# Cross-attention on one core: the denominators' two sums joined on VectorE, one set multiplied behind the first round on TensorE

## The chip, the cores and the metric

The kernel runs on one core of a Trainium2 chip. The metric is the device time of one execution in microseconds (us). Engines are named as in the profile: PE (TensorE), DVE (VectorE), ACT (ScalarE), POOL (GpSimd) and SP (SyncE, which issues most transfers).

## The reference, cut to what matters

Three blocks follow each other, each added to `x`: a cross-attention of 2 x 512 queries over 2 x 8192 context rows, a self-attention with gates, and a quantised feed-forward. The change lies in the first one:

```python
def _L0_xattn_ref(x, context, Wq, bq, Wk, bk, Wv, bv, Wo, bo):
    q = x @ Wq.T + bq                       # 16 heads of 32
    k = context @ Wk.T + bk
    v = context @ Wv.T + bv
    ...
    attn = jnp.einsum('bihd,bjhd->bhij', q, k) * SCALE
    attn = jax.nn.softmax(attn, axis=-1)
    out = jnp.einsum('bhij,bjhd->bihd', attn, v)
    out = out.reshape(B, NQ, IN_DIM)
    return out @ Wo.T + bo
...
x = x + _L0_xattn_ref(_layernorm(x, axis=-1), ctx_768, ...)
x = x + _L0_attn_ref(_layernorm(x, axis=-1), ...)
x = x + _L0_ffn_ref(_layernorm(x, axis=-1), ...)
```

The softmax divides, for each query and head, by the sum of all 8192 exponentials. How that sum is put together is what the change touches.

## The kernel before, in words

Keys, values and queries are projected ahead and lie in memory. `attend` then works through 8 groups (`BG`: 2 batches times 4 sets of 4 heads). The queries of a group are 512 columns. A group has 16 chunks of 512 keys; two chunks are a round, so a group has 8 rounds (`ROUNDS`). A round has 16 units: a unit is 128 keys and a pair of heads, and its exponentials are a tile of 128x1024 in `pr`.

For each unit TensorE makes the scores (L719, into one of three PSUM buffers `sps`), ScalarE their exponentials (L806), and TensorE multiplies them with the values (L732), adding up in `ops`. TensorE runs three units of scores ahead; the order of scores and values within a round is written by hand in `BURSTS`, pairs of (units of scores made, units of values taken).

The denominators need the sum of the exponentials over all keys. For units 0 to 13 of a round VectorE adds them up in `total` (L843 copies the first two, L846 adds the others); for units 14 and 15 a transfer that GpSimd issues once a round adds them into `last_total` (L699, which begins afresh in each group's first round). `gathered` counts that transfer's landings, `summed` VectorE's adds. When a group is over, `finish_sums` multiplies both sums with a matrix of ones (L744), which adds them up over the 128 partitions and leaves each denominator in all 32 rows of its head, in the bank `ops` that the group's output has left: ScalarE has copied the output to `ot` (L794, `o_copied`). Then `den_done` rises, VectorE takes reciprocals in four quarters (L823, one a round, in place of `total`), multiplies `ot` by them (L827) and adds the bias of the values (L832).

All this is done inside the next group: `finish_sums` of the group before stands in the first round behind the burst that brings the values taken to `FINISH` = 10 units, and `divide` behind unit 13 of rounds 0 to 5. The last group has no successor, so its sums are multiplied and divided behind the loop.

SyncE loads in program order: at the start of a group the next group's queries (`load_queries`, L639 and L642), then chunk by chunk the keys in two halves of three transfers each (L651, counted by `k_loaded`) and the values (L655). The scores of the first unit of a half chunk wait for its `k_loaded`. A buffer of exponentials is used again when its values are taken and its sum is made (the waits ahead of L806).

Of the kernel before, what the change touches and what calls it, by code (L numbers as in the profile page):

```python
# [33 lines left out]
PAIRS = J // 2  # L34
# [524 lines left out]
def attend(nc, qh_d, ql_d, kh_d, kl_d, v_d, shift_h_d, shift_l_d, ot, bvT, ones, projection):  # L559
# [6 lines left out]
    with ExitStack() as ctx:  # L566
        m = Stage(nc, ctx, "a")
# [11 lines left out]
        total = m.sb("total", [P, 2, J, T])  # L579
        last_total = m.sb("last_total", [P, J, T])  # L580
# [8 lines left out]
        s_done, exp_done, pv_done, summed = m.sem("s_done"), m.sem("exp_done"), m.sem("pv_done"), m.sem("summed")  # L589
        o_copied, den_done, den_inverted, divided = (  # L590
            m.sem("o_copied"), m.sem("den_done"), m.sem("den_inverted"), m.sem("divided"))

        gathered = m.sem("gathered")
        QUARTERS = 4

        PV_CREDIT = 2 * UNITS
        SUM_CREDIT = BY_DMA

        FINISH = 10

        BURSTS = ((3, 2), (3, 2), (2, 2), (3, 4), (3, 4), (2, 2))
        SUMS = BY_DMA

        def place(u):

            return 2 * PLACES[u // 2] + u % 2
# [16 lines left out]
        ROUNDS = NCH // 2  # L623
# [6 lines left out]
        def is_group(n, k):  # L630

            return isinstance(n, int) and n == k

        with nc.Block() as block:
# [45 lines left out]
            @block.gpsimd  # L680
            def _(pool):
                pool.memset(ones[:, :], 1.0).then_inc(ones_set, 1)
                for s in range(2):
                    pool.wait_ge(ones_set, s + 1)
                    pool.memset(ks[3 * HD:ROWS, s, :, :].bitcast(F32), 1.0).then_inc(ones_set, 1)
                pool.wait_ge(ones_set, 3)
                projection.add_bias(pool)
                for n in range(BG):
                    for i in range(ROUNDS):
                        at = n * ROUNDS + i  # L690
                        if at == BG * ROUNDS - 1:

                            break
                        pool.wait_ge(exp_done, (at + 1) * (2 * UNITS))
                        if i:
                            pool.wait_ge(gathered, at * 16)
                        elif n:
                            pool.wait_ge(den_done, n)
                        pool.dma_start(last_total[:, :, :].rearrange("p j t -> p (j t)"),  # L699
                                       pr[:, NP - 2:NP, :, :].rearrange("p u e t -> p (u e t)"),  # L700
                                       accum_op=ALU.add if i else ALU.bypass).then_inc(gathered, 16)
                pool.wait_ge(gathered, (BG * ROUNDS - 1) * 16)

            @block.tensor
            def _(pe):
# [30 lines left out]
                def finish_sums(n, r):  # L736

                    last = int(is_group(n, BG - 1))
                    pe.wait_ge(summed, (n + 1) * (ROUNDS * SUMS) + last * (2 * UNITS - BY_DMA) + SUM_CREDIT)
                    pe.wait_ge(gathered, ((n + 1) * ROUNDS - last) * 16)  # L740
                    pe.wait_ge(o_copied, n + 1)
                    for opens, part in ((True, total[:, r, :, :]), (False, last_total)):
                        for j in range(J):
                            mm = pe.matmul(o_ps[r][j * HD:(j + 1) * HD, :], ones[:, 0:HD], part[:, j, :],  # L744
                                           start=opens, stop=False, skip_group_check=True)
                    mm.then_inc(den_done, 1)

                def two_chunks(n, r, i, loads, q_loads, following, first=False):
# [12 lines left out]
                    for made, taken in BURSTS:  # L761
# [10 lines left out]
                        u += taken  # L772
                        if first and not is_group(n, 0) and u == FINISH:
                            finish_sums(n - 1, 1 - r)
# [11 lines left out]

                every_group(pe, group)
                finish_sums(BG - 1, 1)

            @block.scalar  # L790
# [21 lines left out]
            @block.vector  # L812
            def _(dve):
                dve.sem_inc(summed, SUM_CREDIT)

                def divide(n, r, i, tile):

                    inv = total[:, r, 0, :]
                    if i < QUARTERS and tile == 6:
                        part = slice(i * (T // QUARTERS), (i + 1) * (T // QUARTERS))  # L820
                        if i == 0:
                            dve.wait_ge(den_done, n + 1)
                        dve.reciprocal(inv[:, part], o_ps[r][:, part]).then_inc(den_inverted, 1)  # L823
                    if i == QUARTERS and tile == 6:
                        dve.wait_ge(o_copied, n + 1)
                        dve.wait_ge(den_inverted, (n + 1) * QUARTERS)
                        dve.tensor_tensor(ot[:, n, :], ot[:, n, :], inv, ALU.mult).then_inc(divided, 1)  # L827
                    if i == QUARTERS + 1 and tile == 6:
                        if n == 0:
                            dve.wait_ge(bv_loaded, 16)  # L830
                        dve.wait_ge(divided, n + 1)
                        dve.tensor_scalar(ot[:, n, :], ot[:, n, :], bv[:, n % G:n % G + 1], None, ALU.add)  # L832

                for n in range(BG):
                    to = total[:, n % 2, :, :]
                    for i in range(ROUNDS):
                        at = n * ROUNDS + i
                        for u in range(2 * UNITS if at == BG * ROUNDS - 1 else BY_DMA):

                            part = to[:, u % PAIRS * 2:u % PAIRS * 2 + 2, :]  # L840
                            dve.wait_ge(exp_done, at * (2 * UNITS) + (u + 1))
                            if i == 0 and u < PAIRS:
                                dve.tensor_copy(part, pr[:, place(u), :, :]).then_inc(summed, 1)  # L843
                            else:
                                dve.wait_ge(summed, at * SUMS + (u - 1 + SUM_CREDIT))
                                dve.tensor_tensor(part, pr[:, place(u), :, :], part, ALU.add).then_inc(summed, 1)  # L846
                            if n and u % PAIRS:
                                divide(n - 1, (n - 1) % 2, i, u // PAIRS)
                for i in range(ROUNDS):
                    for tile in range(BY_DMA // PAIRS):  # L850
                        divide(BG - 1, 1, i, tile)
# [876 lines left out]
def build(nc, x, ctxT, wqT, bqT, wkT, bkT, wvT, bvT, woT, bo, w_q, w_k, w_v, g_q, g_k, w_o, b_o,  # L1728
# [9 lines left out]
    with ExitStack() as ctx:  # L1738
# [11 lines left out]
        with ExitStack() as inner:  # L1750
            n = Stage(nc, inner, "mid")
            ot = n.sb("ot", [P, BG, T])
            projection = Projection(x_sb, n.sb("w", [P, G, D]), n.sb("bias", [P, D]))
            projection.prepare(Stage(nc, inner, "o"), woT, bo)
            attend(nc, qh_d, ql_d, kh_d, kl_d, v_d, shift_h_d, shift_l_d, ot, bvT, ones, projection)

            nc.clear_and_free_semaphores(nc.allocated_since(stages_start))
            nc.all_engine_barrier()
            q_sb, k_sb, v_sb = n.sb("q", [P, NT, D]), n.sb("k", [P, NT, D]), n.sb("v", [P, NT, D])
            projection.begin(Stage(nc, inner, "oy"))  # L1760
            with ExitStack() as weights:
                rings = ([a[:, t:t + 2, :].rearrange("p t d -> p (t d)") for a in (q_sb, k_sb) for t in (4, 6)],
                         [ot[:, n:n + 2, :].rearrange("p n t -> p (n t)") for n in range(0, BG, 2)])
                quantiser = WeightQuantiser(Stage(nc, weights, "weights"), (w1T, w2T), ternary, ones, wmean, rings,
                                            (projection.y_done, NT))
                project_self(nc, x_sb, ident, projection, ot, w_q, w_k, w_v, gammaT, betaT, q_sb, k_sb, v_sb, quantiser)
            gT, gate = ot, n.sb("gate", [P, NT * NH])
            normalise_heads(nc, ident, g_q, g_k, q_sb, k_sb, parts_d, gate, gT, projection.w[:, 0, :])
            fT = n.sb("fT", [P, BG, T])
            projection.prepare(Stage(nc, inner, "p"), w_o, b_o)  # L1770
            attend_self(nc, parts_d, v_sb, gate, gT, fT, projection)
            projection.begin(Stage(nc, inner, "py"))
            add_projection(nc, projection, fT, "py")
# [37 lines left out]
```

## Time and profile before

| | |
|---|---|
| median of 3 runs | 2556.24 us (2551.46, 2556.24, 2557.47) |
| the profiled execution | 2552.16 us, its span 2550.3 us |
| busy, of the span | PE 2338.6 us (92%), DVE 2264.0 (89%), ACT 1971.8 (77%), POOL 304.1 (12%) |
| L846, VectorE's adds | 882 instructions, 1014.3 us busy |
| L806, exponentials | 1024 instructions, 966.1 us busy |
| L719, scores; L732, values | 593.3 and 520.4 us busy |

The span is the time from the first to the last instruction of the profiled execution; its own time also holds what lies around it, here 1.9 us. A busy share is an average over stages with different limits. Matmuls overlap each other, so the sums of single lines can exceed what the engine as a whole was busy. An fp32 matmul (L732, L744) leaves two records, so its counts are twice its instructions; the scores (L719) leave one.

### The profile page before, as it was taken

The page shows a single profiled execution, that of the slowest core. Times are in us where ns is not written, and L with a number is a line of the kernel's source. Part 1 is how long each engine was busy: PE and PEld are TensorE (multiplying, and loading weights), DVE is VectorE, ACT ScalarE, POOL GpSimd, SP SyncE. Part 2 cuts the span into 40 slices and gives each one's busy share as a digit, 9 for nine tenths or more (in the row PEclk, how much of TensorE's full clock was granted, in tenths as well). Part 3 has the DMA queues.
Part 4 walks back from the last instruction along what each step waited for, and adds up shares of the span by engine and source line. Part 5 has one row for each costly group of instructions (what it writes and reads, how often), then busy time and mean ns, then how long its engine had stood idle before and what let it go on. Part 6 is the DMA issues. An engine that isn't in the chain of part 4 may idle for free. (4 is left out here: it accounts for less than half of the span.)

```text
span 2550.3 us, 39092 instructions
## 1 busy us (share of the span) xinstructions
PE 2338.6 (92%) x12103; PEld 1183.5 (46%) x12103; DVE 2264.0 (89%) x2235; ACT 1971.8 (77%) x2205; POOL 304.1 (12%) x317
## 2 busy tenths in 40 slices
PE   6999999979999995899999999999999998839696
PEld 3655555545555552344444444444444444723272
DVE  3799999999999998899999999999999997770487
ACT  3788888868888885798989898989999883348274
POOL 1112221222221210300000000000000002001000
PEclk9999999989999996999999999999999999969898
DMA  5334333424333431888888889897888773557000
GB/s 189 124 128 165 127 136 125 166 80 157 140 132 127 157 115 61 207 192 192 197 194 193 194 190 206 185 206 182 198 194 191 183 161 128 186 181 170 1 1 33
DMA packets 222846, 388.43 MB, mean 152 GB/s; under 512 B 22928, under 2 KB 121488, under 8 KB 213648
## 3 DMA queue, kind: packets, MB, share of 16 engines
q1 hardware_dynamic: 213680, 321.26, 42.7%
q0 software_dynamic: 9072, 66.06, 13.5%
q8 instruction: 41, 0.67, 0.1%
q14 instruction: 53, 0.43, 0.1%
HBM read 205.71 MB, written 115.47 MB: 126 GB/s over the span
## 5 line engine op out<-in xcount | busy, mean ns | idle before, releaser
L806 ACT ACTIVATE a_pr<-a_sps 128x1024 f32<-128x1024 f32 x1024 | 966.1, 1039 | 130.2 <-PE a_sps L719 128.0
L846 DVE TENSOR_TENSOR a_total<-a_pr,a_total 128x1024 f32<-128x1024 f32 x882 | 1014.3, 1227 | 17.6 <-ACT a_pr L806 17.6
L383 ACT ACTIVATE c_copied<-c_sps 128x1024 bf16<-128x1024 f32 x640 | 634.8, 1024 | 162.8 <-PE c_sps L442 149.5
L719 PE MATMUL a_sps<-a_qs,a_ks 98*128 98x512 f32 x2048 | 593.3, 419 | 17.3 <-DMA a_ks<-keys_low 12.9
L719 PEld LDWEIGHTS a_sps<-a_qs,a_ks 98*128 98x128 f32 x2048 | 349.8, 188 | 416.1 <-ACT a_pr L806 345.4
L732 PE MATMUL a_ops<-a_pr,a_v 128*32 128x512 f32 x4096 | 520.4, 603 | 0.0
L480 DVE TENSOR_REDUCE c_direct<-c_sps 128x2 f32<-128x1024 f32 x384 | 460.2, 1219 | 23.9 <-PE c_sps L442 23.3
L489 DVE TENSOR_TENSOR c_top<-c_copied,c_top 128x2048 bf16<-128x2048 bf16 x300 | 364.8, 1217 | 0.7 <-ACT c_copied L383 0.7
L416 PE MATMUL c_pps<-context_parts,context_wk 128*128 128x512 f32 x1152 | 336.0, 419 | 20.4 <-DVE c_kl L474 14.0
L422 PE MATMUL c_pps<-context_wv,context_parts 128*128 128x512 f32 x1152 | 336.2, 419 | 0.0
L442 PE MATMUL c_sps<-c_kh,context_qh 32*128 32x512 f32 x2048 | 293.1, 504 | 27.8 <-DVE c_direct L480 24.8
L416 PEld LDWEIGHTS c_pps<-context_parts,context_wk 128*128 128x128 f32 x1152 | 198.3, 189 | 115.0 <-issue 52.1
L422 PEld LDWEIGHTS c_pps<-context_wv,context_parts 128*128 128x128 f32 x1152 | 198.4, 189 | 90.6 <-issue 61.1
L442 PEld LDWEIGHTS c_sps<-c_kh,context_qh 32*128 32x128 f32 x2048 | 120.7, 184 | 223.2 <-issue 152.5
L732 PEld LDWEIGHTS a_ops<-a_pr,a_v 128*32 128x32 f32 x4096 | 93.9, 108 | 217.0 <-issue 155.2
L699 POOL DMA_DIRECT2D a_last_total<-a_pr x63 | 51.8, 822 | 985.4 <-ACT a_pr L806 985.4
L125 POOL TENSOR_TENSOR context_parts<-context_cx,context_parts 128x512 fp32r<-128x512 f32 x90 | 115.4, 1282 | 327.2 <-DVE c_top L489 298.6
L474 DVE SCALAR_TENSOR_TENSOR c_kl<-c_pps,c_bk,c_kh 128x512 fp32r<-128x512 f32 x128 | 95.4, 746 | 19.6 <-ACT c_kh L371 19.6
L371 ACT ACTIVATE c_kh<-c_pps,c_bk 128x512 fp32r<-128x512 f32 x128 | 87.3, 682 | 13.7 <-PE c_pps L416 13.7
L1478 ACT ACTIVATE r_res<-r_s,r_bias 128x1024 f32<-128x1024 f32 x64 | 68.2, 1111 | 23.6 <-PE r_s L1443 23.4
L120 POOL TENSOR_TENSOR context_parts<-context_cx,c_one 128x512 fp32r<-128x512 f32 x30 | 36.6, 1219 | 358.1 <-DVE c_top L489 316.0
L375 ACT ACTIVATE c_vs<-c_pps 128x512 f32<-128x512 f32 x128 | 75.9, 593 | 4.2 <-PE c_pps L422 4.2
(195 smaller groups left out, 1335.5 us busy)
## 6 DMA issues: line engine op xcount, KB each, us to landing
a_ks<-keys_high SPq DMA_DIRECT2D x512, 128.0 KB, 3.7
a_last_total<-a_pr POOLq DMA_DIRECT2D x63, 1024.0 KB, 8.3
keys_high<-c_kh SPq DMA_DIRECT2D x32, 1024.0 KB, 4.4
keys_low<-c_kl SPq DMA_DIRECT2D x32, 1024.0 KB, 6.7
values<-c_vs SPq DMA_DIRECT2D x32, 1024.0 KB, 8.0
a_ks<-keys_low SPq DMA_DIRECT2D x256, 128.0 KB, 4.1
a_v<-values SPq DMA_DIRECT2D x128, 256.0 KB, 4.5
context_cx<-in_context SPq DMA_DIRECT2D x32, 768.0 KB, 4.2
```

The lines of the kernel that those rows point to most:

```text
L125: pool.tensor_tensor(self.parts[1][:, s, k, :], self.cx[:, s, k, :], self.parts[0][:, s, k, :].bitcast(F32), ALU.subtract).then_inc(self.l ...
L383: act.activation(copied[:, a // 2 % 2, a % 2, :], s_ps[SLOTS[s * NS + n]][:, :, :].rearrange("p e k -> p (e k)"), ACT.Copy).then_inc(s_cop ...
L416: last = pe.matmul(p_ps[0][:, :], wk[wp][:, k, t * P:(t + 1) * P], cxp[cp][:, s, k, :], start=first, stop=final)
L422: last = pe.matmul(p_ps[1][:, :], cxp[cp][:, s, k, t * P:(t + 1) * P], wv[wp][:, k, :], start=first, stop=final)
L442: last = pe.matmul(s_ps[SLOTS[s * NS + n]][:, e, :], qh[rows, b * G + g, q * P:(q + 1) * P], kh[rows, s, g, :], start=True, stop=True)
L474: dve.scalar_tensor_tensor(out=kl[:, s, u, :], in0=p_ps[0][:, :], scalar=bk[:, u:u + 1], in1=kh[:, s, u, :].bitcast(F32), op0=ALU.add, op1 ...
L480: dve.tensor_reduce(direct[:, s, d, :], s_ps[SLOTS[s * NS + n]][:, :, :], AX.X, ALU.max).then_inc(s_reduced, 1)
L489: dve.tensor_tensor(to, unit, to, ALU.max).then_inc(merged, 1)
L719: last = pe.matmul(s_ps[SLOTS[u]][:, e, :], ks[:, s, j, t * P:(t + 1) * P], qs[:, r, j, :], start=True, stop=True)
L732: last = pe.matmul(o_ps[r][rows, :], v[:, s, t, rows], pr[:, place(u), e, :], start=opens, stop=False, skip_group_check=True)
L806: act.activation(pr[:, place(u), :, :], s_ps[SLOTS[u]][:, :, :], ACT.Exp).then_inc(exp_done, 1)
L846: dve.tensor_tensor(part, pr[:, place(u), :, :], part, ALU.add).then_inc(summed, 1)
```

## The change

The diff raises `FINISH` from 10 to 16, so that `finish_sums` stands behind the first round's last values. Behind unit 11 of that round VectorE waits for the last transferred sums and adds `last_total` to its own `total` of the group before (128x2048, one instruction), and counts `joined`. `finish_sums` waits for that and multiplies one set of four matmuls; only for the last group it multiplies both sets as before. GpSimd's first transfer of a group waits for `joined` in place of `den_done`. `divide` is called with the round before, so that all its steps come a round later.

```diff
@@ -590,13 +590,13 @@
         o_copied, den_done, den_inverted, divided = (
             m.sem("o_copied"), m.sem("den_done"), m.sem("den_inverted"), m.sem("divided"))
 
-        gathered = m.sem("gathered")
+        gathered, joined = m.sem("gathered"), m.sem("joined")
         QUARTERS = 4
 
         PV_CREDIT = 2 * UNITS
         SUM_CREDIT = BY_DMA
 
-        FINISH = 10
+        FINISH, JOINED = 16, 11
 
         BURSTS = ((3, 2), (3, 2), (2, 2), (3, 4), (3, 4), (2, 2))
         SUMS = BY_DMA
@@ -695,7 +695,7 @@
                         if i:
                             pool.wait_ge(gathered, at * 16)
                         elif n:
-                            pool.wait_ge(den_done, n)
+                            pool.wait_ge(joined, n)
                         pool.dma_start(last_total[:, :, :].rearrange("p j t -> p (j t)"),
                                        pr[:, NP - 2:NP, :, :].rearrange("p u e t -> p (u e t)"),
                                        accum_op=ALU.add if i else ALU.bypass).then_inc(gathered, 16)
@@ -739,7 +739,12 @@
                     pe.wait_ge(summed, (n + 1) * (ROUNDS * SUMS) + last * (2 * UNITS - BY_DMA) + SUM_CREDIT)
                     pe.wait_ge(gathered, ((n + 1) * ROUNDS - last) * 16)
                     pe.wait_ge(o_copied, n + 1)
-                    for opens, part in ((True, total[:, r, :, :]), (False, last_total)):
+                    parts = ((True, total[:, r, :, :]), (False, last_total))
+                    if not last:
+
+                        pe.wait_ge(joined, n + 1)
+                        parts = parts[:1]
+                    for opens, part in parts:
                         for j in range(J):
                             mm = pe.matmul(o_ps[r][j * HD:(j + 1) * HD, :], ones[:, 0:HD], part[:, j, :],
                                            start=opens, stop=False, skip_group_check=True)
@@ -816,7 +821,7 @@
                 def divide(n, r, i, tile):
 
                     inv = total[:, r, 0, :]
-                    if i < QUARTERS and tile == 6:
+                    if 0 <= i < QUARTERS and tile == 6:
                         part = slice(i * (T // QUARTERS), (i + 1) * (T // QUARTERS))
                         if i == 0:
                             dve.wait_ge(den_done, n + 1)
@@ -844,8 +849,13 @@
                             else:
                                 dve.wait_ge(summed, at * SUMS + (u - 1 + SUM_CREDIT))
                                 dve.tensor_tensor(part, pr[:, place(u), :, :], part, ALU.add).then_inc(summed, 1)
+                            if n and i == 0 and u == JOINED:
+                                dve.wait_ge(gathered, n * ROUNDS * 16)
+                                dve.wait_ge(summed, n * ROUNDS * SUMS + SUM_CREDIT)
+                                before = total[:, (n - 1) % 2, :, :]
+                                dve.tensor_tensor(before, last_total[:, :, :], before, ALU.add).then_inc(joined, 1)
                             if n and u % PAIRS:
-                                divide(n - 1, (n - 1) % 2, i, u // PAIRS)
+                                divide(n - 1, (n - 1) % 2, i - 1, u // PAIRS)
                 for i in range(ROUNDS):
                     for tile in range(BY_DMA // PAIRS):
                         divide(BG - 1, 1, i, tile)
```

On TensorE, in the first round of a group (`a_sps` are the scores, `a_ops` the outputs and denominators, `a_pr` the exponentials), the program before has two sets behind the values of four units:

```order
L732 MATMUL a_ops<-a_pr,a_v 32x512 x8
L744 MATMUL a_ops<-a_total,all_ones 32x512 x4
L744 MATMUL a_ops<-a_last_total,all_ones 32x512 x4
L719 MATMUL a_sps<-a_qs,a_ks 128x512 x6
L732 MATMUL a_ops<-a_pr,a_v 32x512 x8
L719 MATMUL a_sps<-a_qs,a_ks 128x512 x4
L732 MATMUL a_ops<-a_pr,a_v 32x512 x4
L782 UNCONDITIONAL_BRANCH
```

The changed program has one set, ahead of the branch into the loop over the other rounds:

```order
L732 MATMUL a_ops<-a_pr,a_v 32x512 x8
L719 MATMUL a_sps<-a_qs,a_ks 128x512 x6
L732 MATMUL a_ops<-a_pr,a_v 32x512 x8
L719 MATMUL a_sps<-a_qs,a_ks 128x512 x4
L732 MATMUL a_ops<-a_pr,a_v 32x512 x4
L749 MATMUL a_ops<-a_total,all_ones 32x512 x4
L787 UNCONDITIONAL_BRANCH
```

The scores of three units (L719 x6), the values of four (L732 x8), the scores of two and the values of two moved ahead of the denominators' matmuls.

On VectorE, from the start of the second group on, with what each instruction waits for (`a_pr` are the exponentials, `mid_ot` the outputs), before:

```order
L843 COPY a_total<-a_pr 128x1024 [waits a_exp_done] x2
L846 TENSOR_TENSOR a_total<-a_pr,a_total 128x1024 [waits a_summed,a_exp_done] x12
L823 RECIPROCAL a_total<-a_ops 128x128 [waits a_den_done]
L846 TENSOR_TENSOR a_total<-a_pr,a_total 128x1024 [waits a_summed,a_exp_done] x14
L823 RECIPROCAL a_total<-a_ops 128x128
```

And in the changed program:

```order
L848 COPY a_total<-a_pr 128x1024 [waits a_exp_done] x2
L851 TENSOR_TENSOR a_total<-a_pr,a_total 128x1024 [waits a_summed,a_exp_done] x10
L856 TENSOR_TENSOR a_total<-a_last_total,a_total 128x2048 [waits a_summed,a_gathered]
L851 TENSOR_TENSOR a_total<-a_pr,a_total 128x1024 [waits a_summed,a_exp_done] x16
L828 RECIPROCAL a_total<-a_ops 128x128 [waits a_den_done]
```

The add of 128x2048 came in two adds ahead of the first round's end, and the first reciprocal moved behind the second round's adds (two of the first round and fourteen of the second).

## Rows read from the trace of the kernel before

**Rows 1.** Windows: busy time by engine in the second group, clock, DMA share, GB/s
```profile
core 0: us, PE busy (x) PEld busy (x) DVE busy (x) ACT busy (x) POOL busy (x), PEclk, DMA share, GB/s
1161.90:1296.60 134.70, 134.17 (x789) 55.95 (x786) 131.58 (x119) 121.60 (x130) 6.93 (x9) 1.00 0.86 194
```

**Rows 2.** Timeline of GpSimd around the second group's start; transfers by line
```profile
start us, us, engine line op out<-in xcount [idle before <-releaser]
1161.71 0.86 POOL L699 DMA_DIRECT2D a_last_total<-a_pr  x1 [15.64 <-ACT a_pr L806]
1180.70 0.56 POOL L699 DMA_DIRECT2D a_last_total<-a_pr  x1 [18.13 <-ACT a_pr L806]
1197.19 0.86 POOL L699 DMA_DIRECT2D a_last_total<-a_pr  x1 [15.93 <-ACT a_pr L806]
...
a_last_total<-a_pr POOLq DMA_DIRECT2D x63, 1024.0 KB, 8.3
```

**Rows 3.** Timeline of TensorE's matmuls, first and second round of that group
```profile
1174.13 1.92 PE L732 MATMUL a_ops<-a_pr,a_v 128*32 128x512 f32 x16
1175.87 1.04 PE L744 MATMUL a_ops<-a_total,all_ones 128*32 128x512 f32 x8
1176.72 1.04 PE L744 MATMUL a_ops<-a_last_total,all_ones 128*32 128x512 f32 x8
1177.70 1.65 PE L719 MATMUL a_sps<-a_qs,a_ks 98*128 98x512 f32 x6
...
1183.27 0.96 PE L719 MATMUL a_sps<-a_qs,a_ks 98*128 98x512 f32 x3
...
1192.33 1.92 PE L732 MATMUL a_ops<-a_pr,a_v 128*32 128x512 f32 x16
1194.18 1.65 PE L719 MATMUL a_sps<-a_qs,a_ks 98*128 98x512 f32 x6
```

**Rows 4.** Timeline of VectorE in the same two rounds
```profile
1163.98 0.69 DVE L843 COPY a_total<-a_pr 128x1024 f32<-128x1024 f32 x1 [0.63 <-ACT a_pr L806]
1165.99 13.71 DVE L846 TENSOR_TENSOR a_total<-a_pr,a_total 128x1024 f32<-128x1024 f32 x12 [1.32 <-ACT a_pr L806]
1179.62 0.95 DVE L823 RECIPROCAL a_total<-a_ops 128x128 f32<-128x128 f32 x1
1181.36 1.23 DVE L846 TENSOR_TENSOR a_total<-a_pr,a_total 128x1024 f32<-128x1024 f32 x1 [0.78 <-ACT a_pr L806]
1182.97 1.22 DVE L846 TENSOR_TENSOR a_total<-a_pr,a_total 128x1024 f32<-128x1024 f32 x1 [0.39 <-ACT a_pr L806]
...
1197.74 0.95 DVE L823 RECIPROCAL a_total<-a_ops 128x128 f32<-128x128 f32 x1
1198.60 3.43 DVE L846 TENSOR_TENSOR a_total<-a_pr,a_total 128x1024 f32<-128x1024 f32 x3
```

**Rows 5.** A line's instructions: ns shortest/median/longest, first and last start in us
```profile
L1318 DVE TENSOR_TENSOR mid_k<-mid_k,h_root x2: 2284/2288/2291, 2242.5 to 2244.7; 128x2048 f32<-128x2048 f32 x2
```

**Rows 6.** Timelines of VectorE and TensorE at the end of the attention
```profile
2093.52 11.44 DVE L846 TENSOR_TENSOR a_total<-a_pr,a_total 128x1024 f32<-128x1024 f32 x10
...
2105.02 1.06 PE L744 MATMUL a_ops<-a_total,all_ones 128*32 128x512 f32 x8 [2.06 <-DVE a_total L846]
```

**Rows 7.** SyncE's issues, and the key half's times to landing, first and sixth boundary
```profile
1170.28 0.83 SPq L651 DMA_DIRECT2D a_ks<-keys_high  x2
1171.20 0.38 SPq L651 DMA_DIRECT2D a_ks<-keys_low  x1
...
DMA to landing us min/median/max: 5.0/5.1/6.5
...
1842.26 0.38 SPq L651 DMA_DIRECT2D a_ks<-keys_low  x1
...
DMA to landing us min/median/max: 5.4/5.6/5.9
```

**Rows 8.** The same for the first group, and TensorE's wait there
```profile
1029.80 0.38 SPq L651 DMA_DIRECT2D a_ks<-keys_low  x1
...
DMA to landing us min/median/max: 10.1/10.2/11.7
...
1041.66 0.76 PE L719 MATMUL a_sps<-a_qs,a_ks 98*128 98x512 f32 x2 [1.44 <-DMA a_ks<-keys_low]
```

**Rows 9.** ScalarE's waits for VectorE in the attention: us in total, times, longest
```profile
ACT a_pr L806 <- DVE a_total L846: 0.7, 1, 0.7
```

## The prediction

> **What bounds the kernel now.** The change lies in the attention stage alone, so I read that stage. First the windows by group [rows 1]: in the group from 1161.90 to 1296.60 us TensorE is busy 134.17 of 134.70 us, VectorE 131.58, ScalarE 121.60, at a granted clock of 1.00, the 2.4 GHz level. A busy TensorE is a modelled quantity, so the second view is the round's length, read from GpSimd's transfer, which is issued when the sixteenth exponential of a round is done [rows 2]: 16.49 us between 1180.70 and 1197.19, but 18.99 between 1161.71 and 1180.70, the first round of a group. The other rounds of a group are within 0.02 us of 16.48 whether VectorE has a reciprocal in them or not; so TensorE's own sequence sets the round, and VectorE stays behind it without holding it.
>
> The third view is TensorE's timeline [rows 3]. In an ordinary round the matmuls of four value units (L732, 1192.33) are followed by scores (1194.18) after 1.85 us. In the first round the same step takes from 1174.13 to 1177.70, 3.57 us: the eight matmuls of L744 cost 1.72. The other 0.79 of the 2.51 us by which that round is longer lies ahead of them (ScalarE's copy of the previous output), and the change leaves it alone.
>
> The fourth view is VectorE [rows 4]. From 1165.99 twelve adds run back to back to 1179.62, 1.136 us each. It waits 0.63 and 1.32 us at the start of the first round and again for two exponentials at the start of the second; elsewhere it has no idle time. At the end of the stage [rows 6] its ten last adds run to 2104.96, and TensorE waits 2.06 us for them before L744. So inside the stage TensorE sets the pace, and at its end VectorE does. That split decides what the change is worth.
>
> **What the change does, part by part.**
>
> *Four matmuls fewer at each of seven group boundaries.* Half of 1.72 us is 0.86 (the two sets start 0.85 apart, 1175.87 and 1176.72). TensorE gains 7 x 0.86 = 6.0 us, if nothing else becomes late.
>
> *The remaining four stand behind the round's last values.* They then lie ahead of the scores that started at 1183.27, and the scores that stood behind L744 (1177.70) come 1.72 us earlier in their round. That burst is units 14, 15 and 16; unit 16 is the first of the next round and waits for the first half of the next keys (`k_loaded`). What is late next is therefore that transfer. It is issued by SyncE behind the loading of the next group's queries, and both stand where they stood. The half's last transfer is issued at 1171.20 and takes 6.5 us, so it is there at 1177.7 [rows 7]. Unit 16 is the fifth of the six matmuls from 1177.70, so it ran at about 1178.7 and will be asked for at 1177.0. Worked out alike at the six boundaries that load queries (there the last transfer was issued at 1171.20, 1304.98, 1439.85, 1573.61, 1707.96 and 1842.26 and took 6.5, 6.2, 6.3, 7.0, 6.6 and 5.9; the first and last are shown), the half comes after the new time by 0.72, -0.13, 0.47, 0.60, 0.22 and -0.52 us. The trace has one such stall: in the first group, where no L744 stands between, the half was issued at 1029.80, took 11.7 us, and the unit ran at 1041.66 after 1.44 us of waiting [rows 8], 0.16 after the landing; with an estimated 0.08 for a weight load that is no longer hidden I add 0.24 to each. The stalls are 0.96, 0.11, 0.71, 0.84, 0.46 and 0, together 3.1 us. The bounds are 0 (every half in time) and 1.7 at each of the six, as in the first group.
>
> So TensorE gains 6 x 0.86 - 3.1 = 2.1 us up to the last boundary.
>
> *The add of 128x2048 on VectorE.* Its nearest row is L1318, a tensor-tensor operation of that size in fp32: 2.29 us long, and its two instructions start 2.2 apart [rows 5]. Two of the stage's adds would take 2 x 1.136 = 2.27. I take 2.20, between 2.13 (two spacings less a fixed part of 0.14, an estimate) and 2.45 (two full L846 of 1.22). The Trainium skill, page "VectorE: DVE Perf Modes", section "The perf-mode tier table", speaks against giving VectorE this work: an fp32 `tensor_tensor` is held to one element a cycle, with 2293 ns at 2048 elements, where a copy has a faster mode. By that figure instead of the row's spacing the sum below would be 0.1 us worse.
>
> Does VectorE have room? Per group it now idles 0.63 + 1.32, and in the second round (1181.36 - 1179.62) - 0.86 = 0.88 and (1182.97 - 1181.36) - 1.14 = 0.47, the unhindered spacings being those of 1197.74 to 1198.60 and of the adds [rows 4]: together 3.3 us. Out of that come 2.20 for the add and 0.86 for the shorter group, less the stalls; 0.2 to 1.2 us are left. It still catches up at the start of every group, so the lag is not handed on. But it no longer catches up in the second round. In the last group this is paid at the end: from that group's third unit VectorE runs without a pause to its last add, with 2.20 us more work and 1.35 us (0.88 + 0.47) less idle time.
>
> *The new waits.* VectorE's wait for `gathered` stands ahead of two adds; the last transfer of a group is issued at 1161.71 and takes 8.3 us [rows 2], the wait is reached near 1177.3, so it costs nothing; without that cover it would hold VectorE up to the 1.9 us that TensorE has to spare. The sum is joined at 1165.99 + 10 x 1.136 + 2.3 = 1179.7, TensorE comes to its four matmuls at 1183.27 - 1.72 = 1181.5 or later. GpSimd's first transfer of the group waits for `joined` and for the round's exponentials, which end at about the same moment (1180.70 - 1.72 + 0.8); its result is wanted a round later. ScalarE waited for VectorE's sums once in the whole stage, for 0.7 us [rows 9]; VectorE's lag grows by at most 1.7 us, and eight exponentials, half of a 16.48 us round, lie between most sums and the next use of their place. The divisions a round later are the same eight instructions of VectorE, all inside the group, so they cost nothing.
>
> *The sum.* The stage ends with VectorE: -2.1 (its last group starts earlier) + 2.20 - 1.35 = **-1.2 us**. On the profiled execution's own 2552.16 us that is 2551.0. The three timed runs were 2551.46, 2556.24 and 2557.47, so the profiled one is near the fast end; from 2554.2, the middle of all four, the forecast is **2553.0 us**.
>
> **The rivals.**
>
> 1. *The keys are in time*, because the transfers shift too. Then TensorE gains 5.16 up to the last boundary and the sum is -5.16 + 2.20 - 1.35 = -4.3: 2549.9 us. For it: two of the six landings do no harm even now. Against it: the transfers that delay the keys are all issued ahead of the moved matmuls.
> 2. *VectorE's end is hidden*, or its add is cheaper than any row shows: the whole 6.0, 2548.2 us. Against it: the 2.06 us wait at the end [rows 6].
> 3. *VectorE becomes the bound* (slower). All its idle time, 6 x 1.95 at the starts and 7 x 1.35 in the second rounds, 21.1 us, is then filled, and seven adds cost 7 x J; the total is 7J - 21.1. It passes zero at J = 3.0 us and +7.7 at J = 4.1. For it: 131.6 of 134.7 us are busy already. Against it: 2.29 us in rows 5.
> 4. *Keys later still*: 1.7 us at six boundaries makes TensorE lose 5.0 instead of gaining 5.2; the sum is +5.9, 2560.1 us. Against it: it happened only at the start of the stage, where the first loads were still under way.
> 5. *Nothing moves*: the four matmuls were hidden anyway. Against it: the 1.72 us are visible seven times.
>
> **How the numbers follow.** A difference under 0.3% (7.7 us) is about what a measurement of this kernel cannot tell from none. Chances: forecast 0.58, first rival 0.18, second 0.06, third 0.05, fourth 0.08, fifth 0.05. All but the third, and part of the fourth with the spread of runs, stay within 7.7 us: faster 0.05, same 0.87, slower 0.08. The range runs from the second rival on the profiled execution's own time (2546) to the highest run with 1.5 us on it (2559).
>
> **What would show it.** In the profile after: L749 in seven groups with four matmuls (0.86 us), the first round 18.1 to 19.1 us instead of 18.99, TensorE waiting for `keys` at unit 16 in four or five boundaries, 0.1 to 1.0 us each; one 128x2048 add of about 2.29 us a group; VectorE without idle time in second rounds, and TensorE waiting 3 to 5 us for the last sums instead of 2.06. I am wrong if those key waits are missing, if the joined sum arrives after TensorE, or if ordinary rounds are no longer 16.48.

## The result, and the profile after

The changed kernel took 2548.88 us in the median (2547.46 to 2554.01, 20 runs), the kernel before on the same chip 2554.02 (2550.68 to 2557.47, 20 runs). The ratio is 0.9982 with a 95% interval of 0.9975 to 0.9989: 4.6 us less, between 2.8 and 6.4 (the medians lie 5.1 apart). That is faster by less than 0.3%, as forecast; but the forecast of -1.2 us lies outside that interval, and the first rival (-4.3) lies in it.

The group's window and GpSimd's rounds [rows 1, 2] have these counterparts. TensorE is idle for 0.96 us of the window instead of 0.53, VectorE is a little busier (the window in [rows 1] is 0.37 us longer than its group, which lasts 134.33):

```profile
core 0: us, PE busy (x) PEld busy (x) DVE busy (x) ACT busy (x) POOL busy (x), PEclk, DMA share, GB/s
1164.40:1298.57 134.17, 133.21 (x780) 55.49 (x776) 131.94 (x119) 121.23 (x130) 6.55 (x9) 1.00 0.86 194
```

GpSimd's first transfer of the group is released by VectorE's new add now, and the ordinary rounds are 16.48 us still (1216.06 to 1232.54):

```profile
1182.79 0.56 POOL L699 DMA_DIRECT2D a_last_total<-a_pr  x1 [17.63 <-DVE a_total L856]
...
1216.06 0.85 POOL L699 DMA_DIRECT2D a_last_total<-a_pr  x1 [15.61 <-ACT a_pr L811]
1232.54 0.85 POOL L699 DMA_DIRECT2D a_last_total<-a_pr  x1 [15.63 <-ACT a_pr L811]
```

TensorE's timeline at the first boundary, against [rows 3]: the values of four units are followed by scores at once, unit 16 (the last two matmuls of that burst) waits for its keys, and four matmuls of L749, eight records, stand behind the round's last values:

```profile
1176.73 1.92 PE L732 MATMUL a_ops<-a_pr,a_v 128*32 128x512 f32 x16
1178.59 1.20 PE L719 MATMUL a_sps<-a_qs,a_ks 98*128 98x512 f32 x4
1180.21 0.70 PE L719 MATMUL a_sps<-a_qs,a_ks 98*128 98x512 f32 x2 [0.43 <-DMA a_ks<-keys_low]
1180.85 1.92 PE L732 MATMUL a_ops<-a_pr,a_v 128*32 128x512 f32 x16
1182.70 1.20 PE L719 MATMUL a_sps<-a_qs,a_ks 98*128 98x512 f32 x4
1183.83 1.06 PE L732 MATMUL a_ops<-a_pr,a_v 128*32 128x512 f32 x8
1184.71 1.04 PE L749 MATMUL a_ops<-a_total,all_ones 128*32 128x512 f32 x8
1185.68 0.50 PE L719 MATMUL a_sps<-a_qs,a_ks 98*128 98x512 f32 x1
```

From the last values (1183.83) to the next scores (1185.68) it is 1.85 us; from values of two units to scores it is 0.99 without the denominators (1182.28 to 1183.27 in the trace before; the second start is in [rows 3]), so the set costs 0.86.

```profile
1182.28 1.06 PE L732 MATMUL a_ops<-a_pr,a_v 128*32 128x512 f32 x8
```

VectorE's timeline in the same rounds, against [rows 4]: the idle time at the start of the first round is there still (0.89 and 1.32 us; in the groups after this one 0.9 to 1.5 us of it are left), that of the second round is gone. The 2.29 us add takes 2.20 of VectorE's time (1179.94 to 1182.14), and sixteen adds follow without a pause over the round's border:

```profile
1166.57 0.69 DVE L848 COPY a_total<-a_pr 128x1024 f32<-128x1024 f32 x1 [0.89 <-ACT a_pr L811]
1168.58 11.45 DVE L851 TENSOR_TENSOR a_total<-a_pr,a_total 128x1024 f32<-128x1024 f32 x10 [1.32 <-ACT a_pr L811]
1179.94 2.29 DVE L856 TENSOR_TENSOR a_total<-a_last_total,a_total 128x2048 f32<-128x2048 f32 x1
1182.14 18.25 DVE L851 TENSOR_TENSOR a_total<-a_pr,a_total 128x1024 f32<-128x1024 f32 x16
1200.30 0.96 DVE L828 RECIPROCAL a_total<-a_ops 128x128 f32<-128x128 f32 x1
```

The end of the stage, against [rows 6] (VectorE, then TensorE): TensorE waits 3.58 us for the last sums instead of 2.06.

```profile
2086.33 18.29 DVE L851 TENSOR_TENSOR a_total<-a_pr,a_total 128x1024 f32<-128x1024 f32 x16
...
2104.68 1.07 PE L749 MATMUL a_ops<-a_total,all_ones 128*32 128x512 f32 x8 [3.58 <-DVE a_total L851]
```

Whole executions differ by some microseconds for reasons outside the change (the last section shows one), so below I also compare one stretch of each profile: from the first scores of the second group to the end of VectorE's last add. Before it is 945.22 us, after 942.29: 2.93 less. The second to the seventh group, which lie whole in it, last 134.33 us each before, and 134.17, 133.79, 133.51, 133.90, 133.48 and 133.51 after.

### The profile page after: what moved, and what is told of

Read it like the earlier page. It is cut to its first block and busy times, and to the rows that moved or that the text cites. A ratio compares the mean times of both kernels' runs of the same rounds, so it can differ in the third digit from the quotient of the medians.

```text
span 2549.3 us, 38998 instructions
## 1 busy us (share of the span) xinstructions
PE 2334.3 (92%) x12044; PEld 1183.6 (46%) x12047; DVE 2277.0 (89%) x2242; ACT 1972.5 (77%) x2205; POOL 303.7 (12%) x317
## 3 DMA queue, kind: packets, MB, share of 16 engines
q0 software_dynamic: 9072, 66.06, 13.6%
## 5 line engine op out<-in xcount | busy, mean ns | idle before, releaser
L719 PE MATMUL a_sps<-a_qs,a_ks 98*128 98x512 f32 x2048 | 596.4, 420 | 18.4 <-DMA a_ks<-keys_low 12.8
L719 PEld LDWEIGHTS a_sps<-a_qs,a_ks 98*128 98x128 f32 x2048 | 351.1, 189 | 418.7 <-ACT a_pr L811 353.6
L732 PE MATMUL a_ops<-a_pr,a_v 128*32 128x512 f32 x4096 | 520.1, 603 | 0.0
L732 PEld LDWEIGHTS a_ops<-a_pr,a_v 128*32 128x32 f32 x4096 | 93.9, 108 | 217.2 <-issue 153.9
```

What stands on the lines that cost most here:

```text
L719: last = pe.matmul(s_ps[SLOTS[u]][:, e, :], ks[:, s, j, t * P:(t + 1) * P], qs[:, r, j, :], start=True, stop=True)
L732: last = pe.matmul(o_ps[r][rows, :], v[:, s, t, rows], pr[:, place(u), e, :], start=opens, stop=False, skip_group_check=True)
```

## The experiments

| kernel | ratio to before, 95% interval | runs | first scores of second group to last add, us | against 945.22 |
|---|---|---|---|---|
| before, again | one run, 2557.20 us | 1 | 945.36 | +0.14 |
| after | 0.9982 [0.9975, 0.9989] | 20 | 942.29 | -2.93 |
| after, again | 0.9988 [0.9979, 0.9997] | 11 | 942.75 | -2.47 |
| late_only | 1.0016 [1.0007, 1.0026] | 11 | 948.38 | +3.16 |
| half_kept | 0.9977 [0.9968, 0.9986] | 11 | 941.06 | -4.16 |
| keys_first | 0.9975 [0.9966, 0.9984] | 11 | 940.97 | -4.25 |
| double_add | 1.0022 [1.0012, 1.0031] | 9 | 951.35 | +6.13 |
| half_tail | 0.9971 [0.9962, 0.9980] | 11 | 940.37 | -4.85 |
| half_tail_keys | 0.9972 [0.9961, 0.9982] | 8 | 940.07 | -5.15 |

The two repeats, late_only and half_kept ran together on one chip, the last four together on one. In the six timings of a kernel that gained, the timed gain is 0.6 to 2.6 us larger than the stretch's. Outside the stretch the profiles' spans hold 1603.9 to 1609.8 us, those of the kernel before 1605.1 and 1609.8, so they show no source for that rest, and it stays open.

**Both kernels again**, without an edit, to see how far the keys' landing varies.

> The kernel before, unchanged, for a second sample of when the first half of the keys of a group's third chunk lands. Theory A (the size of the stalls is chance: the half lands earlier or later by some tenths of a microsecond from execution to execution): the six landings after the group's first scores again lie between 16.7 and 18.2 us, but each boundary's own value differs from that of the first profile by up to 0.8 us, and their mean by up to 0.4. Theory B (the landing is fixed by the order of the transfers, and the changed kernel has them earlier): the six values of the first profile (18.0, 17.1, 17.7, 17.9, 17.5, 16.7) come back within 0.2 us. Ordinary rounds 16.48 us, first rounds 18.99 by both.

> The changed kernel, unchanged, timed on the chip of the runs beside it. Theory A (the prediction's sum with stalls that vary: from -4.3 us without a stall to -1.2 with 3.1 us of them): 2.5 to 4.5 us faster than before, ratio 0.9982 to 0.9990; stalls at unit 16 at some of the six boundaries, other boundaries than in the first profile, together 0.5 to 3 us; from the second group's first scores to VectorE's last add 941 to 944 us against 945.2 before. Theory B (the gain has another source than the four matmuls): that stretch is shorter than 940.9 us, which is the sum without any stall.

When the first half of the third chunk's keys has landed, counted from the first scores of its group, at the six boundaries:

```
before         18.00 17.11 17.71 17.89 17.53 16.73   mean 17.50
before, again  18.00 17.29 17.40 17.18 17.60 17.32   mean 17.47
after          17.75 17.36 17.02 17.49 16.80 16.90   mean 17.22
after, again   18.13 17.35 17.00 17.55 16.93 16.92   mean 17.31
```

Neither theory holds whole. Single landings of the kernel before moved by up to 0.7 us between two executions, as theory A has it. But four of the changed kernel's six came back within 0.06 us and a fifth within 0.13, and its means are 0.2 to 0.3 earlier, which is nearer to theory B. Unit 16, unhindered, is asked for 17.29 us after the group's first scores; the delays read from unit 16's start are 0.6, 0.2, 0, 0.3, 0, 0 in the first profile of the changed kernel and 1.0, 0.2, 0, 0.4, 0, 0 in the second, with 0.08 us more behind each for the slower start of the burst.

**late_only**: the new place alone. VectorE adds nothing, GpSimd's transfer waits for `den_done` as before; the division stays a round later.

```diff
-                    if not last:
-                        pe.wait_ge(joined, n + 1)
-                        parts = parts[:1]
...
-                            if n and i == 0 and u == JOINED:
-                                dve.wait_ge(gathered, n * ROUNDS * 16)
...
-                            pool.wait_ge(joined, n)
+                            pool.wait_ge(den_done, n)
```

> Only the new place: TensorE still multiplies both sets, eight matmuls, but behind the first round's last values, VectorE adds nothing together, the division is a round later. Theory A (the gain is the four matmuls saved; the place gains nothing and makes unit 16 ask for its keys 1.72 us earlier): TensorE gains 0 and loses the stalls, 0.5 to 3.1 us; VectorE has its idle time of the second rounds back; 0.5 to 3 us slower than before, ratio 1.0002 to 1.0012, the second group's first scores to VectorE's last add 945.5 to 948. Theory B (the place is what pays, since ScalarE no longer pauses in the middle of the round): 3 us faster or more, ratio 0.9990 or less.

It was slower, by 4.1 us (1.8 to 6.6), a little more than theory A had it. Its groups last 134.79, 134.35, 134.77, 135.43, 134.89 and 134.35 us: those with a late half are longer, those without are as before (134.33). The place gains nothing and costs the stalls; theory B falls. The longest stall, on TensorE's timeline of its fourth boundary:

```profile
1578.53 1.21 PE L719 MATMUL a_sps<-a_qs,a_ks 98*128 98x512 f32 x4
1580.59 0.70 PE L719 MATMUL a_sps<-a_qs,a_ks 98*128 98x512 f32 x2 [0.85 <-DMA a_ks<-keys_low]
```

The stretch grew by 3.16 us, 0.56 more than the six groups together did (2.60). That rest lies in the last group, on VectorE: the first reciprocal no longer stands ahead of the second round's adds, and VectorE idles there for 0.39 and 1.48 us, where the kernel before has 0.78 and 0.39 (as in [rows 4]). TensorE then waits 2.66 us for the last sums instead of 2.06 (VectorE, then TensorE):

```profile
1988.48 2.36 DVE L847 TENSOR_TENSOR a_total<-a_pr,a_total 128x1024 f32<-128x1024 f32 x2 [0.39 <-ACT a_pr L807]
1992.32 6.90 DVE L847 TENSOR_TENSOR a_total<-a_pr,a_total 128x1024 f32<-128x1024 f32 x6 [1.48 <-ACT a_pr L807]
...
2106.82 1.38 PE L745 MATMUL a_ops<-a_total,all_ones 128*32 128x512 f32 x8 [2.66 <-DVE a_total L847]
```

By itself the later division is thus not free; in the changed kernel VectorE has no idle time left in that round.

**half_kept**: the saved matmuls alone, at the old place.

```diff
-        FINISH, JOINED = 16, 11
+        FINISH, JOINED = 10, 5
```

> Only the saved matmuls: VectorE's add stands behind unit 5 in place of unit 11, and TensorE multiplies the one set where both stood, behind ten units of values. Theory A: unit 16 is asked for 0.86 us earlier instead of 1.72, so its keys are late by 0 to 0.3 us at one or two boundaries only; TensorE gains nearly 5.16 us up to the last boundary, VectorE's end pays 2.2 - 1.35: 4.0 to 4.5 us faster than before, ratio 0.9982 to 0.9985, groups of 133.47 us, the second group's first scores to the last add 940.8 to 941.5. Theory B (the place pays): at most 1 us faster, ratio 0.9996 or more.

The stretch came out as expected, 941.06, and the groups last 133.59, 133.50, 133.51, 133.51, 133.51 and 133.52 us: 0.74 to 0.83 less than before. TensorE's timeline of the first:

```profile
1172.89 1.92 PE L732 MATMUL a_ops<-a_pr,a_v 128*32 128x512 f32 x16
1174.63 1.04 PE L749 MATMUL a_ops<-a_total,all_ones 128*32 128x512 f32 x8
1175.61 1.78 PE L719 MATMUL a_sps<-a_qs,a_ks 98*128 98x512 f32 x6
1177.31 1.92 PE L732 MATMUL a_ops<-a_pr,a_v 128*32 128x512 f32 x16
```

The scores behind the set run as one burst of six, unit 16 in it. The whole gain is in the saved set; moving it six units later gave part of it away again.

**keys_first**: the changed kernel with the cause of the stall taken away, the keys' first half issued ahead of the queries.

```diff
+                        if behind is not None and h == 0:
+                            behind()
...
+                    def queries():
+                        if not is_group(n, 0):
+                            sp.wait_ge(s_done, n * NU)
+                        load_queries(n + 1, 1 - r)
+
+                    peeled = int(0 < n < BG - 1)
+                    if peeled:
+                        for s in range(2):
+                            load(n * NCH + (s + 2), s, n * NU + (s + 1) * UNITS, None if s else queries)
...
```

> The changed kernel, but from the second to the seventh group SyncE issues the first half of the third chunk's keys ahead of the next group's queries instead of behind them. Theory A (what is left of the loss at unit 16 is the late keys, and nothing else): unit 16 never waits, the second to sixth groups last 133.47 us each, the second group's first scores to VectorE's last add take 940.9 us (945.2 - 5.16 + 0.85) against 942.3 and 942.8 in the two profiles of the changed kernel; ratio to before 0.9980 to 0.9985. Theory B (the queries then stand ahead of other keys and values, which come late in turn, so the transfers and not their order are short): groups longer than 133.8 us, no gain over the changed kernel.

SyncE's issues at the first boundary, keys ahead of queries now, as [rows 7] has them the other way round:

```profile
1164.61 2.40 SPq L651 DMA_DIRECT2D a_ks<-keys_high  x2
1167.05 0.77 SPq L651 DMA_DIRECT2D a_ks<-keys_low  x1
1167.86 0.99 SPq L639 DMA_DIRECT2D a_qs<-queries_high  x1
```

The half lands 12.6 to 13.6 us after the group's first scores, about four before it is asked for; groups last 133.55 and five times 133.50; the stretch is 940.97, where 940.9 was expected. TensorE's waits inside the stage are listed here for the changed kernel, then for this one (engine and line, waited for: us, times, longest):

```profile
PE a_sps L719 <- ACT a_pr L811: 3.7, 7, 0.5
PE a_ops L749 <- DVE a_total L851: 3.6, 1, 3.6
PE a_sps L719 <- DMA a_ks<-keys_low: 0.6, 2, 0.4
```

```profile
PE a_sps L728 <- ACT a_pr L820: 3.7, 7, 0.5
PE a_ops L758 <- DVE a_total L860: 3.6, 1, 3.6
```

The wait for keys is gone and nothing takes its place: that the late keys are what the change lost on TensorE is shown, not only argued.

**double_add**: VectorE's work at each boundary taken twice.

```diff
+                                dve.tensor_tensor(last_total[:, :, :], last_total[:, :, :], last_total[:, :, :], ALU.max).then_inc(twice, 1)
+                                dve.wait_ge(twice, n)
```

> The changed kernel with VectorE's 128x2048 work at each boundary taken twice: ahead of the add it takes the maximum of the transferred sums with themselves in place, which leaves them as they are. Theory A (VectorE has 3.0 us of room a group, as the third rival of the prediction worked out: 7 J - 21.1): with J about 4.5 us VectorE sets the pace, groups of about 135.4 us, TensorE waits for VectorE's sums; 8 to 12 us slower than before, ratio 1.0031 to 1.0047, the second group's first scores to the last add 953 to 957 us. Theory B (VectorE's idle share was understated and its adds simply move closer together): at most 2.3 us slower than the changed kernel, that stretch 945 us or less.

Right in kind, too high in size: 5.6 us slower than before (3.1 to 7.9), the stretch 6.13 us longer. The two operations take 4.52 us of VectorE (1311.62 to 1316.14):

```profile
1299.06 1.29 DVE L848 COPY a_total<-a_pr 128x1024 f32<-128x1024 f32 x2
1300.26 11.44 DVE L851 TENSOR_TENSOR a_total<-a_pr,a_total 128x1024 f32<-128x1024 f32 x10
1311.62 2.28 DVE L856 TENSOR_TENSOR a_last_total<-a_last_total 128x2048 f32<-128x2048 f32 x1
1313.93 2.29 DVE L858 TENSOR_TENSOR a_total<-a_last_total,a_total 128x2048 f32<-128x2048 f32 x1
1316.14 14.84 DVE L851 TENSOR_TENSOR a_total<-a_pr,a_total 128x1024 f32<-128x1024 f32 x13
```

VectorE has no idle time left from the third group on, and TensorE now waits for the joined sums (VectorE's L858), at six boundaries, and longer at the end (its waits for ScalarE, 3.7 us, and one for keys, 0.8, are left out):

```profile
PE a_ops L749 <- DVE a_total L858: 6.4, 6, 1.1
PE a_ops L749 <- DVE a_total L851: 5.3, 1, 5.3
```

The groups settle at 134.85 us, so VectorE's other work is 134.85 - 4.52 = 130.33 us a group, and its room before the change was 134.33 - 130.33 = 4.0 us, not the 3.3 I added up from [rows 4].

**half_tail** and **half_tail_keys**: half_kept without VectorE's add in the last group; then the keys' first half ahead of the queries as well, in the first group too.

```diff
-                    if not last:
+                    if n < BG - 2:
...
-                            if n and i == 0 and u == JOINED:
+                            if 0 < n < BG - 1 and i == 0 and u == JOINED:
...
-                                divide(n - 1, (n - 1) % 2, i - 1, u // PAIRS)
+                                divide(n - 1, (n - 1) % 2, i - int(n < BG - 1), u // PAIRS)
```

> One set at the old place with VectorE's add behind unit 5, but in the last group both sets are multiplied as in the kernel before, VectorE adds nothing there and divides in the rounds of before. Theory A (the end of the stage is VectorE's, and its add in the last group costs 2.2 - 1.35 = 0.85 us there): the second group's first scores to the last add 940.1 us (945.2 - 5.16) against 941.1 with the add, TensorE's wait for the last sums back from 3.5 to about 2.1 us; ratio 0.9974 to 0.9982. Theory B (the end is TensorE's or the transfers'): two sets more in the last group cost TensorE 0.86 us, the stretch is 941.5 us or more.

> The kernel beside it, and in all groups but the last the first half of the third chunk's keys is issued ahead of the next group's queries, in the first group too, where every profile so far shows TensorE waiting 0.8 to 1.8 us for them. Theory A: the first group is 0.8 to 1.8 us shorter, all later groups 133.47 us; 6 to 7.5 us faster than before, ratio 0.9971 to 0.9977. Theory B (the first loads saturate the transfer queues whatever their order): the wait stays within 0.3 us, no gain over the kernel beside it.

half_tail's stretch is 940.37 us, 0.69 below half_kept's although one of its groups has a stall of 0.3; TensorE's wait at the end is back at 2.04:

```profile
2097.64 2.80 PE L732 MATMUL a_ops<-a_pr,a_v 128*32 128x512 f32 x24
2102.48 1.69 PE L749 MATMUL a_ops<-a_total,all_ones 128*32 128x512 f32 x8 [2.04 <-DVE a_total L851]
```

So the end of the stage is VectorE's, and its add there did cost about what was worked out, 0.7 us for 0.85. At unit 5, though, VectorE's add already meets the transfer: it waited for `gathered` twice, for 3.0 us together, which TensorE did not feel:

```profile
DVE a_total L856 <- DMA a_last_total<-a_pr: 3.0, 2, 2.1
```

half_tail_keys has the shortest stretch, 940.07, which is the sum without any stall (945.22 - 5.16 = 940.06). In its first group unit 16 no longer waits and starts 15.5 us after the first scores; in the other profiles it starts at 16.5 to 17.2, after a wait of 0.4 to 1.8 us in all but one of them. So theory B falls for the wait, but the gain of theory A is not seen either: that group lasted 136.3 us, against 134.8 to 137.5 in the other profiles. It holds a stretch at a granted clock of 0.51, the 1.2 GHz level, and one profile cannot part the two:

```profile
1052.60:1056.10 3.50, 3.50 (x16) 1.36 (x12) 3.50 (x4) 3.04 (x4) 0.00 (x0) 0.51 0.25 77
```

Its time is that of half_tail. half_tail is the best of the timed ratios, 0.9971, but the intervals of half_kept, keys_first and half_tail overlap, and keys_first and half_tail were not timed on one chip with the changed kernel: what the profiles show is a stretch 1.3 to 2.4 us shorter than the changed kernel's.

## Why the prediction came out as it did

*What bounds the kernel*: TensorE inside the stage, VectorE at its end. Right: half_kept and late_only move TensorE's groups by what TensorE does, and half_tail moves the end by VectorE's work.

*Four matmuls, 0.86 us at a boundary*: right. Groups without a stall are 0.74 to 0.89 us shorter, in five kernels, most of them by 0.82 or more.

*The keys become late at unit 16*: right as a mechanism, shown by keys_first; **the size was the step that failed**. The prediction put the stalls at 3.1 us over six boundaries ("0.96, 0.11, 0.71, 0.84, 0.46 and 0"); the two profiles of the changed kernel show about 1.4 and 1.8 with the slower bursts, at three boundaries instead of four or five. The working took six landings of one execution as if they were fixed. A stall is only the part of the landing that comes after the need, which here is a few tenths of a microsecond, while single landings move by as much. With the landings of the second profile of before, the same working would have given 2.6; with those of the two profiles of the changed kernel it gives 1.5 and 1.9, so what it did with a landing was right. The difference of 0.2 us or so in the mean landing is not chance alone as far as two profiles each can tell, and the other kernels with the keys behind the queries do not explain it (means of 17.44 us in late_only, 17.25 in half_kept, 17.19 in double_add, 17.40 in half_tail); why the changed kernel's keys land earlier stays open.

With that term measured the sum holds. The six groups of the changed kernel are together 3.6 us shorter, not 2.1; -3.6 + 0.85 = -2.8, and the stretch is 2.9 shorter (the last group costs 0.70, 139.93 us instead of 139.22). In the second profile it is -3.1 + 0.85 = -2.3 against -2.5. The timed differences are -4.6 (-6.4 to -2.8) and -3.1 (-5.4 to -0.8): what the stretches show lies at the near edge of the first interval and inside the second. By the stretches the truth lies between the forecast and the first rival.

*The add of 128x2048*: right, 2.29 us long and 2.20 of VectorE's time. The figure cited of the Trainium skill for this size (page "VectorE: DVE Perf Modes", section "The perf-mode tier table") is the length, and the trace agrees with it (2293 ns there, 2.29 us here); the sum needs the spacing.

*VectorE has room, and pays at the end*: right in kind. It has no idle time in the second rounds, its lag costs 3.58 us at the end instead of 2.06 (3 to 5 were expected), and half_tail takes that back. Its room was 4.0 us a group instead of 3.3. From a group's first copy to its first add the last group of the trace before takes 3.62 us (1968.37 to 1971.99) and double_add 1.20 (1299.06 to 1300.26): 2.42 us of room, where 1.95 were counted. [rows 4] show the second group, whose first wait is 0.63 us where later groups have 0.89, and the copies come closer together when VectorE is behind, which the idle times in front of them don't show. The rest, 1.58 us where 1.35 were counted, lies in the reciprocals and adds. The third rival therefore starts later than said: with these numbers its total is 7J - 25.6 (6 x 2.42 + 7 x 1.58), zero at 3.7 us instead of 3.0, and for the 4.52 us of double_add, from which they are taken in part, it gives 6.1 where the stretch shows 6.13.

*The waits*: TensorE never waited for the joined sum in the changed kernel, which was ready at 1182.23 for a set that ran at 1184.71. GpSimd's transfer is released by it and not by the exponentials at all seven boundaries, a little later than expected, and nothing waited for that: ScalarE's waits for VectorE [rows 9] are 2.4 us, all of it in the first group, and the same in the second profile of before (GpSimd's waits in the changed kernel, the seven first transfers in the second row):

```profile
POOL a_last_total L699 <- ACT a_pr L811: 860.2, 55, 16.3
POOL a_last_total L699 <- DVE a_total L856: 123.4, 7, 17.6
```

*The total*: 2548.88 us lies inside the range, and a gain under 0.3% was the likeliest case, but the forecast was 4.1 us too high; 3.4 of that is the difference between the forecast and the measured change, of which the stalls are 1.7 (3.1 - 1.4); the other 1.7 is the rest that lies outside the stretch and stays open. The range is 13 us wide and holds the first two rivals as well, so lying inside it says little for the sum.

## What to carry to other kernels

When a change moves an instruction to an earlier time, list what that instruction waits for and compare each arrival with the new time; here the next thing late was in that list, and reordering one transfer gave back what the move lost. Where arrival and need are less than the scatter apart, one execution can't size the stall: take several profiles, and take the bounds for the range. Work given to an engine that is behind but not binding was free here until the stage ended; there 0.7 us of 2.20 were paid, so the last repetition deserves its own schedule.

## What the runs showed of the hardware

Whole executions of one kernel differ by up to 7 us while the stretch above repeats within 0.5 (two profiles each of two kernels). Some of it is the clock in the first group. The stage begins at 1.2 GHz (a granted clock of 0.50 from 1025.0 to 1028.5 us in the first profile of the kernel before), the clock rises to 2.4 within its first 10 us (1.00 from 1028.5 to 1041.7), and in eight of the ten profiles it falls back once more. In the first profile of the kernel before that was a short time around 1042 us, where TensorE had just waited 1.44 us for keys [rows 8]:

```profile
1041.70:1045.80 4.10, 4.10 (x19) 0.84 (x19) 4.10 (x3) 1.06 (x2) 4.10 (x3) 0.58 0.97 189
1045.80:1058.00 12.20, 11.53 (x63) 4.96 (x60) 12.20 (x10) 10.42 (x11) 4.20 (x3) 1.00 0.61 173
```

and in the first profile of the changed kernel a longer one, some ten microseconds later, in a group whose instructions are the same in both:

```profile
1045.80:1058.00 12.20, 10.36 (x44) 4.08 (x40) 12.20 (x10) 8.07 (x10) 4.32 (x3) 0.73 0.53 174
```

The third number from a row's end is the granted clock, 1.00 against 0.73 in the same window. That first group lasted 134.83 us in the one and 137.30 in the other, and 137.44 in the second profile of the kernel before: 2.5 us, about half of the 4.6 by which the change was timed. All ten profiles go by this window: the four with a granted clock of 0.72 or 0.73 in it have a first group of 137.30 to 137.52 us, the five with 1.00 one of 134.81 to 134.85, and half_tail_keys, with 0.86, 136.34. The short fall around 1042 us costs nothing that shows: late_only and keys_first, with 1.00 in both windows, lasted 134.84 and 134.83.
